# Attention sums in two PSUM banks, stage A two blocks ahead of the shared tiles, GpSimd held back, and two buffers for values

## What was changed

Finished sums of the two batches lie in two banks, and the steps after them (copy, turn, normalise) follow in the next unit's first three chunks; the turned sums go back into the bank they came from, and a bank's next sums wait until its rows are normalised. Stage A of blocks 0 and 1 lies in the last head; beside the shared tiles of block n goes stage A of block n+2, and routing's steps on VectorE, cut into more pieces, go beside tiles 24 to 27. Context and x1 are used in place, so GpSimd's two copies per block fall away; its fetch and splits of the next expert's weights wait for normalised rows. The first routed tile's up projection comes ahead of the last shared down projection. The values of projection have two buffers in place of one. Loops over shared tiles and the first head are unrolled.

```diff
...
 A_STEPS = ROUTER
 
-FIRST_A = {KC + 2: CTX_T[0], KC + 3: CTX_T[1], KC + 4: PROJECT[0], KC + 5: PROJECT[1], KC + 8: "normalise",
-           KC + 9: X1_T[0], KC + 10: X1_T[1], KC + 11: ROUTER}
+EARLY_A = 2
+FIRST_A = {KC + 3: [(0, CTX_T[0])], KC + 4: [(0, CTX_T[1])], KC + 5: [(0, PROJECT[0])], KC + 6: [(0, PROJECT[1])],
+           KC + 8: [(0, "normalise"), (0, X1_T[0])], KC + 9: [(0, X1_T[1]), (0, ROUTER)],
+           KC + 10: [(1, CTX_T[0])], KC + 11: [(1, CTX_T[1])], KC + 12: [(1, PROJECT[0])], KC + 13: [(1, PROJECT[1])],
+           KC + 15: [(1, "normalise"), (1, X1_T[0]), (1, X1_T[1]), (1, ROUTER)]}
 
 A_PLACES = {(0, 0): CTX_T[0], (0, 2): CTX_T[1], (1, 0): PROJECT[0], (1, 2): PROJECT[1],
...
-        p_acc, p_ctx = psum[:, 6, :], psum[:, 7, :]
+        p_acc = [psum[:, 7, :], psum[:, 6, :]]
...
-        def steps(last):
-
-
-
-            late = []
+        LATE = ("copy_sums", "turn_context", "context")
+
+        def steps(first, last):
+
+
+
             for c in range(BATCH * KC):
                 more = 2 * c + 4 < PAIRS or not last
                 if more:
                 yield "sums", c
                 if more:
                     yield "scores", 2 * c + 5
-                if last and c in FIRST_A:
-                    yield "stage_a", FIRST_A[c]
-
-                yield from late
-                late = [("context", c // KC)] if c % KC == KC - 1 else []
-            yield from late
+                if last:
+                    yield from (("stage_a", step) for step in FIRST_A.get(c, ()))
+                b, kc = divmod(c, KC)
+                if kc < len(LATE) and (b or not first):
+                    yield LATE[kc], b - 1
+            if last:
+                for what in LATE:
+                    yield what, BATCH - 1
...
-                sp.dma_start(v_d[bass.ds(t * BLK, BLK), :].rearrange("(j p) c -> p j c", p=P), v_blk[:, :, :]).then_inc(v_stored, 16)
+                sp.dma_start(v_d[bass.ds(t * BLK, BLK), :].rearrange("(j p) c -> p j c", p=P), v_blk[par][:, :, :]).then_inc(v_stored[par], 16)
...
+            for stored in v_stored:
+                sp.wait_ge(stored, (NBLK // 2 + 1) * 16)
...
-            def load_x_res(a):
-                sp.dma_start(x_res[:, :, :], x_blocks[a]).then_inc(x_res_loaded, 16)
-
-            load_x_res(0)
-            with sp.Fori(1, NBLK) as a:
-                sp.wait_ge(a_out, a * A_STEPS - A_STEPS + PROJECT[1] + 1)
-                load_x_res(a)
+            for a in range(NBLK):
+                if a:
+                    sp.wait_ge(a_out, a * A_STEPS - A_STEPS + PROJECT[1] + 1)
+                if a == EARLY_A:
+                    sp.wait_ge(av_done, HEADS * BATCH * KC + CREDIT_AV)
+                sp.dma_start(x_res_of(a)[:, :, :], x_blocks[a]).then_inc(x_res_loaded, 16)
 
...
-            def stage(a):
-                nc.gpsimd.tensor_tensor(ctx_stage[:, :, :], context[:, bass.ds(a * JB, JB), :],
-                                        one_col[:, :].unsqueeze(2).to_broadcast([P, JB, EMBD]), ALU.mult).then_inc(ctx_staged, 1)
-                add_bias(a)
-
             def add_bias(a):
                 pool.wait_ge(x_res_loaded, 16 * a + 16)
-                nc.gpsimd.tensor_tensor(x_res[:, :, :], x_res[:, :, :],
+                nc.gpsimd.tensor_tensor(x_res_of(a)[:, :, :], x_res_of(a)[:, :, :],
                                         bo_row[:, :].unsqueeze(1).to_broadcast([P, JB, EMBD]), ALU.add).then_inc(x_res_ready, 1)
 
-            def keep_x1(a):
+            pool.wait_ge(late_loaded, LATE_PARAMS * 16)
+            for a in range(NBLK):
+                add_bias(a)
+                rstd_of(ln_a, a + 1, 0)
+
                 pool.wait_ge(x1_ready, a + 1)
-                nc.gpsimd.tensor_tensor(x1[:, bass.ds(a * JB, JB), :], x1_blk[:, :, :],
-                                        one_col[:, :].unsqueeze(2).to_broadcast([P, JB, EMBD]), ALU.mult).then_inc(x1_kept, 1)
-
-            def staged_before(a):
-                pool.wait_ge(a_in, a * A_STEPS - A_STEPS + CTX_T[1])
-
-            pool.wait_ge(late_loaded, LATE_PARAMS * 16)
-            add_bias(0)
-            rstd_of(ln_a, 1, 0)
-            pool.wait_ge(ctx_normed, BATCH * HEADS + 1)
-            stage(1)
-            keep_x1(0)
-            fetch(1, expert(0), 1)
-            split(1, 1, 0)
-            rstd_of(ln_a, 2, 0)
-            keep_x1(1)
-            with pool.Fori(2, NBLK) as a:
-                staged_before(a)
-                stage(a)
-                rstd_of(ln_a, a + 1, 0)
-                keep_x1(a)
-            split(1, 1, 1)
-            split(1, 1, 2)
+                if a == EARLY_A - 1:
+                    pool.wait_ge(ctx_normed, BATCH * HEADS + 1)
+                    fetch(1, expert(0), 1)
+                if EARLY_A <= a < EARLY_A + 3:
+                    split(1, 1, a - EARLY_A)
...
                 if k in CTX_T + X1_T:
                     act.wait_ge(a_in, a * A_STEPS + k)
                     if k == X1_T[0]:
-                        act.wait_ge(f_xt_lo, a * JB + 1)
-                    dst = ctx_t[:, k - CTX_T[0], :] if k in CTX_T else x1_t[:, k - X1_T[0], :]
+                        act.wait_ge(f_xt_lo, (a - 1) * JB + 1)
+                    dst = ctx_t_of(a)[:, k - CTX_T[0], :] if k in CTX_T else x1_t[a % 2][:, k - X1_T[0], :]
                     nc.scalar.activation(dst, a_bank, ACT.Copy).then_inc(a_out, 1)
...
-            def turn(h, last_turn):
-                for what, n in steps(last_turn):
+            def turn(h, first_turn, last_turn):
+                for what, n in steps(first_turn, last_turn):
                     if what == "scores":
                         add_band(h, n)
                     elif what == "stage_a":
                         first_stage_a(n)
-                    elif what == "sums" and n % KC == KC - 1:
-                        unit = h * BATCH + n // KC
-                        if last_turn and n == BATCH * KC - 1:
-                            low_x1(0, 0)
+                    elif what == "copy_sums":
+                        if last_turn and n == BATCH - 1:
+                            low_x1(0)
+                        unit = h * BATCH + n
                         dve.wait_ge(av_done, unit * KC + KC + CREDIT_AV)
                         dve.wait_ge(ctx_psum, unit + 1)
-                        copy(acc_sb[:, :], p_acc).then_inc(acc_evac, 1)
+                        copy(acc_sb[:, :], p_acc[n % BATCH]).then_inc(acc_evac, 1)
                     elif what == "context":
-                        b, unit = n, h * BATCH + n
+                        unit = h * BATCH + n
                         dve.wait_ge(ctx_psum, unit + 2)
-                        view = p_ctx.rearrange("p (j t d) -> p j t d", j=JB, d=VCOLS)
+                        view = p_acc[n % BATCH].rearrange("p (j t d) -> p j t d", j=JB, d=VCOLS)
                         nc.vector.reciprocal(recip[:, :, :], view[:, :, :, HEAD_DIM]).then_inc(recip_ready, 1)
                         dve.wait_ge(recip_ready, unit + 1)
-                        rows = context[:, b * KC:(b + 1) * KC, bass.ds(h * HEAD_DIM, HEAD_DIM)]
+                        of = n % BATCH * KC
+                        rows = context[:, of:of + KC, bass.ds((h + n // BATCH) * HEAD_DIM, HEAD_DIM)]
                         tt(rows.rearrange("p (t j) d -> p j t d", j=JB), view[:, :, :, 0:HEAD_DIM],
                            recip[:, :, :].unsqueeze(3).to_broadcast([P, JB, QB, HEAD_DIM]), ALU.mult).then_inc(ctx_normed, 1)
 
...
                         dve.wait_ge(x_res_ready, a + 1)
-                        dve.wait_ge(x1_kept, a + 1)
                     rows = slice(half * JB // 2, (half + 1) * JB // 2)
-                    tt(x1_blk[:, rows, :], a_bank.rearrange("p (j c) -> p j c", c=EMBD), x_res[:, rows, :], ALU.add).then_inc(a_out, 1)
+                    tt(x1_rows(a)[:, rows, :], a_bank.rearrange("p (j c) -> p j c", c=EMBD), x_res_of(a)[:, rows, :], ALU.add).then_inc(a_out, 1)
                     if half:
                         dve.wait_ge(a_out, a * A_STEPS + k + 1)
-                        moments(x1_blk, ln_a, a + 1, 0)
+                        moments(x1_rows(a), ln_a, a + 1, 0)
                 elif k == "normalise":
-                    normalise(x1_blk, x1_ready, ln_a, a + 1, 0)
+                    normalise(x1_rows(a), x1_ready, ln_a, a + 1, 0)
...
-            def take_shared(n, a, j):
+            def take_shared(n):
                 dve.wait_ge(f2_done, n + 1)
-                if j == 0:
-                    dve.wait_ge(x1_kept, a + 2)
-                one = lambda rows: rows[:, bass.ds(n, 1), :].rearrange("p a c -> p (a c)")
-                tt(one(context), one(x1), f_y, ALU.add).then_inc(y_evac, 1)
+                dve.wait_ge(x1_ready, n // JB + 1)
+                tt(context[:, n, :], x1[:, x1_of(n), :], f_y, ALU.add).then_inc(y_evac, 1)
...
 
...
-            with dve.Fori(0, HEADS - 1) as h:
-                turn(h, False)
-            turn(HEADS - 1, True)
```

(175 more changed lines are left out.)

113 lines of the change are left out of this document (50 added, 63 removed).

## What the kernel has to compute

```python
q = shape(hidden_states @ Wq + bq); k = shape(hidden_states @ Wk + bk); v = shape(hidden_states @ Wv + bv)
scores = jnp.einsum('bhqd,bhkd->bhqk', q * scale, k) + position_bias * 8.0
attn = jax.nn.softmax(scores.astype(jnp.float32), axis=-1)
a = jnp.einsum('bhqk,bhkd->bhqd', attn, v)          # then heads joined, @ Wo + bo
x = _layernorm(x + a)
def geglu(x, w1, w2, w3): return jax.nn.gelu(x @ w1, approximate=False) * (x @ w2) @ w3
idx = jnp.argmax(xf @ Wg, axis=-1)                   # one expert of 8 per token
final = geglu(xf, w1s, w2s, w3s) + sum_e where(idx == e, geglu(xf, W1[e], W2[e], W3[e]), 0)
x = _layernorm(x + final)
```

## Where the time went without the edit

| what | value |
|---|---|
| time, median of 3 (lowest, highest) | 1931.62 us (1930.8, 1932.34) |
| profiled execution: its own time, its span | 1930.43 us, 1928.3 us |
| busy of the span: TensorE, ScalarE, VectorE, GpSimd | 91%, 61%, 34%, 22% |
| 35 to 137 us (most of projection) | TensorE busy 70.45 of 102 us, DMA engines 0.94 |
| 190 to 1040 us (attention) | TensorE busy 834.47 of 850 us, ScalarE 829.72 |
| 1150 to 1417 us (shared tiles with stage A) | TensorE busy 267.00 of 267 us, granted clock 1.00 |
| 1417 to 1450 us (last block's stage A ends, hot rows, ranks) | TensorE busy 25.04 of 33 us, granted clock 0.90 |
| 1450 to 1484 us (last shared tiles, wait for routed rows) | TensorE busy 21.14 of 34 us, granted clock 0.88 |
| 1484 to 1560 us (first routed tiles) | TensorE busy 70.62 of 76 us, granted clock 0.94 |
| GpSimd's 32 scatters of x1 | first starts at 1438.46 us, last at 1477.81 us |

### Its profile

One profiled execution on the slowest core, in us unless ns is written; L12 is line 12 of the kernel. 1 busy time (PEld: TensorE's weight loads), 2 busy tenths in 40 slices (PEclk: granted clock), 3 DMA queues, 4 the chain that ended last, 5 costly groups with the idle time before them and its releaser, 6 DMA issues.

```text
span 1928.3 us, 34263 instructions
## 1 busy us (share of the span) xinstructions
PE 1761.3 (91%) x11023; PEld 979.5 (51%) x11024; DVE 665.1 (34%) x1500; ACT 1175.6 (61%) x1444; POOL 431.8 (22%) x260
## 2 busy tenths in 40 slices
PE   6949999999999999999999999999987999999950
PEld 5822222222222222222222388888876787888840
DVE  5832222222222222222222344434462333333335
ACT  2339999999999999999999823332321222222210
POOL 5335000000000000000000051111157956465027
PEclk9979999999999999999999999999998999999985
DMA  7898433424334242342423020000004223122014
GB/s 193 294 204 254 63 57 40 65 32 65 52 45 64 33 65 48 49 63 34 65 45 64 12 77 12 11 11 11 11 15 147 88 87 135 50 91 88 28 46 144
DMA packets 136996, 142.41 MB, mean 74 GB/s; under 512 B 77024, under 2 KB 111456, under 8 KB 132960
## 3 DMA queue, kind: packets, MB, share of 16 engines
q1 hardware_dynamic: 123392, 102.20, 26.2%
q0 software_dynamic: 11248, 39.16, 6.2%
q10 hardware_dynamic: 2320, 0.57, 0.2%
HBM read 99.50 MB, written 42.40 MB: 74 GB/s over the span
## 4 chain that ended last, share of the span: by engine, by line
PE 79%; SPq 5%; POOL 4%; DMA 3%; DVE 3%; ACT 3%; issue 3%; ACTq 0%; DVEq 0%; POOLq 0%
PE psum L1443 23%; PE psum L1427 19%; PE psum L1530 18%; PE psum L1541 9%; PE psum L1550 3%; ACT probs L866 3%; POOL y_rows L793 2%; SPq L575 2%; DMA x_stage<-sorted_x_d 2%; POOL sorted_x_d L767 2%; PE psum L1352 1%; PE psum L1490 1%; PE psum L1456 1%; PE psum L1485 1%; PE psum L1365 1%
## 5 line engine op out<-in xcount | busy, mean ns | idle before, releaser
L866 ACT ACTIVATE probs<-psum 128x1024 f32<-128x1024 f32 x1024 | 946.4, 1108 | 59.4 <-DVE psum L1088 36.3
L1443 PE MATMUL psum<-probs,v_stack 128*32 128x512 f32 x4096 | 546.5, 606 | 0.5 <-ACT probs L866 0.5
L1427 PE MATMUL psum<-q_stack,k_stack 64*128 64x512 f32 x2048 | 458.7, 491 | 19.6 <-ACT probs L866 14.8
L1427 PEld LDWEIGHTS psum<-q_stack,k_stack 64*128 64x128 f32 x2048 | 186.8, 184 | 547.7 <-ACT probs L866 519.4
L1088 DVE TENSOR_TENSOR psum<-psum,band 128x256 f32<-128x256 f32 (+3 forms) x608 | 217.0, 359 | 651.0 <-PE psum L1427 635.1
L1530 PE MATMUL psum<-w_parts,xt_hi 128*128 (+1 forms) x1088 | 352.0, 405 | 9.4 <-issue 5.8
L891 ACT ACTIVATE hidden<-psum 128x512 f32<-128x512 f32 x136 | 81.3, 598 | 323.7 <-PE psum L1530 323.7
L1530 PEld LDWEIGHTS psum<-w_parts,xt_hi 128*128 128x128 f32 x1088 | 202.7, 190 | 61.5 <-issue 17.7
L1530 PE MATMUL psum<-w_parts,xt_lo 128*128 (+1 forms) x544 | 216.7, 398 | 0.0
L734 POOL TENSOR_TENSOR x_res<-x_res,bo_row 128x1024 f32<-128x1024 f32 x8 | 19.2, 2395 | 868.2 <-DMA x_res<-in_L_attn_hidden_states 868.2
L1541 PE MATMUL psum<-w_parts,ht_hi 128*128 (+1 forms) x1088 | 203.3, 288 | 6.8 <-issue 3.4
(11 more groups left out here) (182 smaller groups left out, 1038.7 us busy)
## 6 DMA issues: line engine op xcount, KB each, us to landing
w_raw<-in_L_ffn_W POOLq DMA_DIRECT2D x24, 1024.0 KB, 7.8
k_stack<-k_d SPq DMA_DIRECT2D x64, 256.0 KB
q_stack<-q_d SPq DMA_DIRECT2D x64, 128.0 KB
k_stack<-k_d SPq DMA_DIRECT2D x64, 128.0 KB
k_stack<-far_d SPq DMA_DIRECT2D x64, 112.0 KB
sorted_x_d<-zeros SPq DMA_DIRECT2D x1, 5120.0 KB, 38.9
x_stage<-sorted_x_d SPq DMA_DIRECT2D x37, 128.0 KB, 2.0
sorted_y_d<-y_sb SPq DMA_DIRECT2D x36, 128.0 KB, 1.7
```

The costliest lines, as they stand in the source:

```text
L866: nc.scalar.activation(probs[:, at:at + 2, :], score_buf[BUF[n]], ACT.Exp).then_inc(exp_done, 1)
L1427: last = mm(buf[:, slot, :], k_stack[par][group, kc * P:(kc + 1) * P], q_stack[par][group, at:at + BLK], start=True, stop=True)
L1443: last = mm(p_acc[VCOLS * qb:VCOLS * (qb + 1), :], v_stack[b][:, kc, :], probs[:, c % RING * QB + 2 * half + slot, :], start=kc == 0, stop ...
```

## Measured

Change in run time: -1.2%.

The changed kernel takes 1910.53 us (1908.76 to 1914.72), the one before 1931.98 us in the same comparison (1930.8 to 1933.66): a ratio of 0.9881, 95% interval 0.9867 to 0.9895, so 21.4 us faster where 30 were forecast. The profiled execution has a span of 1907.0 us against 1928.3 before.

The account below looks back on a forecast made before the run. TensorE was taken to set the pace, with its idle time at the joints. Gains of 23 (shared to routed joint), 6 (attention) and 3 us (projection) sum to 32, shaded to 30: 1902 us, range 1888 to 1916.

Parts of the forecast that it names:

- 23 at the joint between shared and routed tiles: Shared to routed tiles: about 30 us of waits and slow clock go, less 5 given back and 2 for stage A's burst.
- 6 in attention: Attention: TensorE's wait for the copied sums, 6.6 us over 16 heads, goes, a gain of 6 us.
- 3 in projection: Projection: two buffers end VectorE's 17.9 us wait for value stores, but busy DMA engines leave only 3 us gain.
- less 2: Whole kernel: the terms' sum of 32 us was shaded to 30.
- forecast 6.6 gone: Before the joint: the rank matmuls' 6.6 us wait for the hot rows goes, as routing begins three tiles earlier.
- forecast about 18 for the joint itself: Shared to routed: 17 us of late start, 3 of slow first tile and 3 of clock go, less 5 given back.
- three tiles (28 us): Shared tiles: with stage A two blocks ahead, routing begins three tiles earlier; plain tiles start 9.31 us apart.
- The 17 us of the forecast: Shared to routed: first routed tile starts 26.4 us after the last shared one, against 9.31 between shared tiles; 17 us go.
- forecast 7.3 + 2: Last head: block 1's stage A, 7.3 us, is moved there, not removed; the burst after the last sums adds about 2.
- the strongest way to end slower: Shared tiles: stage A's burst and routing stall TensorE in each tile, second expert's weights late; about 1942 us, slower 0.02.
- the late weights of the second expert: After the shared tiles: the second expert's weights, fetched only then, come late; part of the about 1942 us case.

## Looking back

### Why the prediction was right about the direction and too large in size

The forecast was 30 us from three places: 23 at the joint between shared and routed tiles, net of what stage A costs in the last head, 6 in attention, 3 in projection, less 2. The kernel became 21.4 us faster (ratio 0.9881, interval 0.9867 to 0.9895). The time came from other places than forecast.

**The main cause of the gain is three small parts and not the large one.** Undone one at a time in the changed kernel: the sums of both batches in one bank, with the order of steps that goes with it, cost 11.2 us (1921.78 us), GpSimd's splits of the next expert's weights back beside VectorE's first routing step 7.5 us (1918.36), one value buffer 5.8 us (1916.42). That is 24.5 us together, against a gain of 21.4. What is left, stage A two blocks ahead with the routing that it lets begin earlier, comes out at 3 us lost; the intervals of the four ratios (2.7 to 3.5 us either way) leave some 8 us open around that, and no run undoes this part by itself. The traces, below, give it the same size.

**Attention (forecast 6, measured 8.6 in 14 heads, 11.2 when undone).** The reading was right: in one bank TensorE waits for VectorE's copy of the sums at each head's end. I priced TensorE's own wait, 6.6 us over 16 heads, 0.4 per head, and a head became 0.63 us shorter (59.88 us instead of 60.51). The term was too small: ScalarE, about as full as TensorE there (829.72 us busy of 850), had lost time too. Its waits between 250 and 1040 us fell from 17.7 to 11.3 us, and were 20.1 with one bank again. How the two kinds of wait add up to 0.63 us was not taken apart. The Trainium skill, in Perfetto Trace Analysis, section Matmuls, says that independent groups should rotate through PSUM banks so that the evacuation of one overlaps the matmuls of the next; the trace agrees, with these 0.6 us per head.

**Projection (forecast 3, measured 7.1 in the trace, 5.8 by time).** I took the engines of the DMA, 94% busy, to give the gain back at the next wait. They did, but later and elsewhere: VectorE's waits of 17.9 us for value stores vanished, the first scores came 17.6 us earlier, and then TensorE waited 12.2 us for the values of head 1, whose loads stood in SyncE's queue behind a zero fill of the sorted rows that takes 33.8 us to issue. What I overlooked is that the same fill set the start of head 1 in the kernel before: it took 33.4 us to issue there, and head 1 began with a wait of 0.19 us for its values. The fill's issue began 8.4 us earlier after the change (129.22 instead of 137.62 us), and head 1 7.1 us earlier. With the fill behind head 1's loads the wait was gone and the kernel took 1899.33 us, 11.5 us less. So the gain was given back not to the next store but to a transfer that stands in the queue ahead of its need; whether the fill holds the loads by its place or by its bytes was not taken apart.

**The wait of the rank matmuls (forecast 6.6 gone, measured 0.7 left).** These matmuls need the hot rows, VectorE's table of which token goes to which expert. The forecast was right in size and wrong in its reason. I put the wait down to routing starting late. In the trace of the kernel before, two of VectorE's five operations on the hot rows took 3.70 and 4.15 us where such an operation takes 0.42, each ending within 0.3 us of a GpSimd split of weights that ran beside it. The change moved the splits. With them put back beside the hot rows, and routing as early as in the changed kernel, an operation took 4.60 us again, the rank matmuls waited 6.0 us, and the kernel took 1918.36 us, 7.5 more than changed. In both traces the long operations are those with both operands in SBUF. The Trainium skill, in SBUF — State Buffer, section Who interferes with whom, says that a DVE instruction with two SBUF inputs contends with a GpSimd instruction that reads SBUF, and that a reduction, or one with a single SBUF input outside the 2-port modes, does not; the traces agree (the reduction between the two long ones took 0.42 us).

**Routing begun earlier (forecast about 18 for the joint itself, measured 7.6).** From the last shared to the third routed up projection it took 50.3 us before and takes 42.7. Routing's steps beside the tiles cost TensorE nothing: those tiles start 9.30 us apart. The step that failed is that the wait for routed rows would go. It was 10.40 us and is 10.3. Two things ate the lead. Routing, in pieces between other work of VectorE, takes from 1386.1 to 1417.9 us, 31.8 us, where it took 22.2 before (1415.4 to 1437.5), 7 of them under the splits; so the scatter begins 27.9 us ahead of the last shared up projection (1418.80 and 1446.69) instead of 19.4 (1438.46 and 1457.82), 8.5 us of lead and not three tiles (28 us). And the change wants the rows earlier: 5.8 us after the start of that up projection (1452.5) instead of 14.2, 8.4 us earlier, since the transpose now stands ahead of a down projection. The two cancel. That the scatters, 40.4 us for all 32, set the time is shown by leaving half of them out: no wait, and 1897.23 us, 13.5 less. That the early place of the transpose costs is what the trace shows with the transpose put behind the last shared ones: the wait fell to 6.6 us and the stretch to the second routed up projection by 2.8; the kernel took 1907.5 us, 3.1 less, with intervals that overlap. The 17 us of the forecast also held 2.8 us of work, the last shared down projection: idle were 13.1 us of them (10.40, 1.57 and 1.09). What was gained is that work (a down projection, then another behind the first routed tile) moved behind the wait, and that less of it runs at the low clock: the down projection behind the wait took 5.09 us instead of 2.85, but the two up projections that took 8.36 and 7.32 us before now take 5.6 and 5.8.

**Stage A of block 1 in the last head (forecast 7.3 + 2, measured 18.9).** The 7.3 us do leave the shared tiles. The 15.8 saved there, from the first to the last up projection, are these, the 6 of the rank wait and 2.6 more, which I put down to the slow clock around that wait without having taken them apart. But moved into the last head they cost 18.9, and four things make up 18.5 of it. The work is 7.3, an estimate from what it took beside the shared tiles. TensorE waited 6.4 us (3.58, 0.79, 0.78 and 1.22) where it had waited 0.8, for a serial chain after the last sums: GpSimd's reciprocal root, VectorE's normalisation, two transposes that each wait for a copy, the router, the copy of the last sums. The matmuls in this chain ran in part at the lower of the clock's two levels, 1.2 GHz: the router's took 3.58 us instead of 1.95, with the transposes and the turn about 2.5 us lost. And in the middle of the head, behind waits of 1.02 and 0.85 us for ScalarE and for the normalised rows, the clock fell as well (granted 0.62 and 0.58 in two stretches of 4 us): sums of 1.93 and 1.89 us instead of 1.07, transposes of 1.04 and 1.11 instead of 0.66, about 3.1 us lost. I allowed 2 for all of this. With block 1's projections one chunk earlier the first wait was 0.41 us instead of 3.58, but only 2.0 us were gained by the trace, and half of that went again into a slower first shared up projection.

**The sum.** 7.1 + 7.0 from projection and attention, 15.8 + 7.6 from the shared tiles and the joint, less 18.9, are 18.6 us at the third routed tile; 2.6 more appear in the routed tiles and were not explained. Stage A and routing, the largest term of the forecast, thus bring 23.4 - 18.9 = 4.5 us, and the 7 us that VectorE no longer loses under the splits are in them: without those, 2 to 3 us lost, as by the runs. Of the strongest way to end slower one half came and one did not. The burst of stage A stalled TensorE and dropped its clock, at the end of the last head and not in each tile; the late weights of the second expert did not matter, TensorE waited 0.85 us for them.

### What to carry to other kernels

Before moving a late producer, look at how long its single operations take: one that is nine times its usual length may be held by another engine's work beside it, as here, and then that work is what has to move. Work that is pulled ahead must be followed to both its ends: when its producer really finishes (steps cut into pieces between other work take longer, here 31.8 us where about 15 were needed without the splits), and when its consumer now asks for it. A serial chain over three engines costs its latency where there is no other work to hide it, and here it cost the clock too. When a buffer frees a stage, look in the issuing queue for what stands ahead of the next loads: here a transfer that nobody needed yet held more time than the buffer did (11.5 us against 5.8).

### What the runs showed of the hardware that I had not expected

The issue of one DMA can hold its queue for long. The second part of the zero fill (0.9 MB behind one of 5 MB) took 33.8 us to issue at 129 us, and GpSimd's queue had loads of weights and bias bands under way beside it. Asked for at 180 us, when SyncE's own queue was the only one with transfers of any size, the two parts took 5.1 and 11.0 us. The DMA engines were full in both stretches (busy share 1.04 and 1.05), so full engines alone are not the reason; which of the rest is was not taken apart.

The clock was lost quickly where a full stage had short gaps. After TensorE's waits of 3.58 and 0.79 us the second transpose, and after 0.78 more the router's 16 matmuls, ran at the lower level, 3.58 us instead of 1.95 for the router, and the granted clock was 0.69 in the mean from 1101 to 1116 us. In the middle of the last head waits of 1.02 and 0.85 us, 1.4 us apart, were followed by the lower level; in the kernel before, waits of 1.16 and 0.42 us in the same head were not (granted clock 1.00).
